# Two layers of attention and experts: input chunks in pairs, later gate set-up, group means from raw tiles, six exponential tiles

**Trace summary.** The page is one execution under the profiler, slowest core; times in us unless marked ns, Lnnn a source line. Parts: engine busy times, 40 slices in busy tenths (PEclk is TensorE's granted clock), DMA queues, the critical chain, the costliest instruction groups (busy, mean ns, idle before and its releaser), DMA issues.

```text
span 3683.8 us, 58225 instructions; the slowest of 8 cores (3642.6 to 3683.8 us)
## 1 busy us (share of the span) xinstructions
PE 3248.9 (88%) x22764; PEld 1326.7 (36%) x22764; DVE 2350.0 (64%) x4106; ACT 1953.0 (53%) x2295; POOL 35.8 (1%) x71
## 2 busy tenths in 40 slices
PE   1889989999989999978738999799999899999896
PEld 1333334444443333322323333444444433332223
DVE  2667577544657777757636665865446677777465
ACT  1688753000249899972126887520002599899611
POOL 0000000000000000000000000000000000000000
PEclk9999989999999999998869999899999999999777
DMA  6011014220000110033370000152200011101233
GB/s 147 10 28 28 25 33 83 51 46 1 1 14 22 34 29 22 19 57 68 81 182 19 26 27 22 30 92 42 46 1 1 17 27 32 26 25 26 45 66 120
DMA packets 78471, 153.79 MB, mean 42 GB/s; under 512 B 45138, under 2 KB 45266, under 8 KB 73844
## 3 DMA queue, kind: packets, MB, share of 16 engines
q0 software_dynamic: 8880, 78.79, 12.1%
q1 hardware_dynamic: 69316, 71.28, 6.4%
HBM read 209.94 MB, written 17.30 MB: 62 GB/s over the span
## 4 chain that ended last, share of the span: by engine, by line
PE 61%; DVE 16%; DMA 9%; ACT 8%; issue 4%; SPq 2%; DVEq 0%; ACTq 0%
PE ps L928 21%; PE ps L656 11%; PE ps L747 9%; PE ps L796 9%; ACT pool L1221 5%; DMA z<-pool 3%; DVE pool L1493 3%; DMA pool<-row_sums 3%; SPq L170 2%; PE ps L774 2%; PE ps L654 2%; DMA row_sums<-z 2%; PE ps L1016 2%; PE ps L645 2%; DVE pool L1510 1%
## 5 line engine op out<-in xcount | busy, mean ns | idle before, releaser
L1221 ACT ACTIVATE pool<-ps,negc 128x1024 bf16<-128x1024 f32 (+3 forms) x1664 | 1659.1, 1071 | 300.2 <-DVE pool L1493 130.4
L928 PE MATMUL ps<-pool 128*128 128x512 bf16 x4096 | 908.2, 382 | 12.1 <-DVE xres L1668 12.1
L656 PE MATMUL ps<-pool 128*64 128x512 bf16 (+1 forms) x5992 | 760.9, 343 | 10.1 <-DVE pool L1443 5.1
L747 PE MATMUL ps<-pool 64*128 64x512 bf16 (+3 forms) x3328 | 637.5, 380 | 105.7 <-ACT pool L1221 91.6
L1493 DVE TENSOR_TENSOR pool<-pool 128x1024 bf16<-128x1024 bf16 x960 | 654.6, 684 | 67.5 <-ACT pool L1221 39.1
L796 PE MATMUL ps<-pool 128*64 128x512 bf16 (+3 forms) x3328 | 661.9, 394 | 2.0 <-DVE pool L1501 1.5
L1668 DVE SCALAR_TENSOR_TENSOR xres<-ps,w,xres 128x512 f32<-128x512 f32 x512 | 378.8, 749 | 386.5 <-PE ps L928 386.4
L928 PEld LDWEIGHTS ps<-pool 128*128 128x128 bf16 x4096 | 397.2, 98 | 502.9 <-issue 26.2
L1159 ACT ACTIVATE lnv<-mv,cst 128x2 f32<-128x2 f32 x64 | 19.2, 300 | 929.0 <-DVE mv L1358 929.0
L747 PEld LDWEIGHTS ps<-pool 64*128 64x128 bf16 x3328 | 159.5, 93 | 687.1 <-ACT pool L1221 480.0
L656 PEld LDWEIGHTS ps<-pool 128*64 128x64 bf16 x5992 | 332.4, 111 | 200.4 <-issue 27.8
(11 more groups left out here) (178 smaller groups left out, 2081.1 us busy)
## 6 DMA issues: line engine op xcount, KB each, us to landing
pool<-row_sums SPq DMA_DIRECT2D x256, 128.0 KB, 2.9
pool<-w_exp POOLq DMA_DIRECT2D x16, 2048.0 KB, 16.1
xres<-x SPq DMA_DIRECT2D x16, 1024.0 KB, 43.6
out<-xres SPq DMA_DIRECT2D x16, 1024.0 KB, 5.9
pool<-w_l1qk POOLq DMA_DIRECT2D x16, 512.0 KB, 5.6
pool<-w_l0o POOLq DMA_DIRECT2D x2, 2048.0 KB, 40.0
z<-pool SPq DMA_DIRECT2D x256, 2.0 KB, 1.7
pool<-w_l1v POOLq DMA_DIRECT2D x8, 512.0 KB, 7.3
```

The source lines that it names most:

```text
L656: ins = pe.go(pe.e.matmul(out[64 * h:64 * h + 64], lhsT[:, 64 * h:64 * h + 64], rhs, start=start, stop=stop, tile_position=(0, 64 * h)))
L747: ins = pe.go(pe.e.matmul(self.bank(2 * sl + h, 512 - c0, c0), self.pl(self.kbuf(hp) + kt * 128, 128, 64 * h, 64 * h + 64), self.pl(qc + h ...
L928: ins = pe.go(pe.e.matmul(self.bank(b), self.pl(P1 + c * 2048 + t * 128, 128), self.pl(self.EXPERT_AT[ex] + c * 1024 + nh * 512, 512), sta ...
L1221: ac.go(ac.e.activation(at[:, :, c0:512], src, AF.Exp, bias=self.negc[:, hp % 2:hp % 2 + 1], scale=1.0)).then_inc(self.t_ex[L].sem)
```

**Old kernel.**

| | before |
|---|---|
| time, median of 3 runs (lowest, highest) | 3669.77 us (3663.61, 3801.67) |
| profiled execution: its time, its span | 3685.38 us, 3683.8 us |
| spans of the 8 cores | 3642.6 to 3683.8 us |
| busy share of TensorE, VectorE, ScalarE | 88%, 64%, 53% |
| chain that ended last: TensorE, VectorE, DMA, ScalarE | 61%, 16%, 9%, 8% |
| input chunk: 16 loads of 1024 KB, issue to landing (median) | 43.6 us |
| weights w_l0o: 2 loads of 2048 KB, issue to landing (median) | 40.0 us |
| 0 to 60 us: TensorE busy, DMA share in the three thirds | 0.00 us; 0.91, 1.03, 0.91 |
| 1840 to 1880 us: TensorE busy, DMA share | 1.73 us, 1.01 |
| 3560 to 3600 us (groups): TensorE, VectorE busy, granted clock | 39.93 us, 32.35 us, 0.81 |

**Task.**

```python
x = x + L0_attn(layernorm(x))     # low-rank q, k, v (256 wide), causal, 16 heads of 64
x = x + L0_ffn(layernorm(x))      # softmax gate over 8 experts, all 8 computed: w[:, e] * (x @ W[e])
x = x + L1_attn(layernorm(x))     # full attention, with its own norm and residual inside
x = x + L1_ffn(layernorm(x))
# L1_ffn: the mean of each 16 tokens is one of 128 groups
groups = h.reshape(b, 128, 16, d).mean(axis=2)          # h = layernorm(x)
scores = relu(groups @ Ws1 + bs1) @ Ws2 + bs2
sel    = groups[top 64 of softmax(scores)]              # attention among the chosen groups,
out    = zeros; out[tokens of the chosen groups] = attention(sel) @ Wo
```

**Change tried.** The input chunks of a sequence are issued so that at most two are under way, and the weight blocks wait: the first for chunk 0, the second for chunk 5, the third for the second. The constants are loaded behind the chunks, and the once-only preparation of the gate's weights runs behind VectorE's part of the first norm. In attention there are six exponential tiles in place of four; the two new ones lie in a part of the pool that is free at that time. In the group stage VectorE no longer writes a normalized tile of 1024 columns: it scales the 128 columns of the mean matrix by the reciprocal deviations of the tokens. TensorE multiplies the raw tile with that and, by one column more, the tokens' means, which are subtracted at the end. Statistics and reciprocal deviations go tile by tile, not in pairs.

```diff
@@ -113,6 +113,7 @@
 WOUT_SPLIT = 6
 LAG = 1
 SUM_LAG = 3
+RING = 6
 
 
 class Ev:
@@ -414,8 +415,8 @@
         self.u_hs, self.u_res = ev("u_hs", 8), ev("u_res", 16)
 
         self.f_wo, self.f_woa = ev("f_wo", 32), ev("f_woa", 32)
-        self.f_stat, self.f_rs = ev("f_stat", 8), ev("f_rs", 8)
-        self.f_x, self.f_g, self.f_g32 = ev("f_x", 16), ev("f_groups", 16), ev("f_g32", 1)
+        self.f_stat, self.f_rs = ev("f_stat", 16), ev("f_rs", 16)
+        self.f_wt, self.f_g, self.f_g32 = ev("f_x", 16), ev("f_groups", 16), ev("f_g32", 1)
         self.f_gt, self.f_gtv = ev("f_gt", 2), ev("f_gtv", 2)
         self.f_h, self.f_ss = ev("f_h", 1), ev("f_ss", 1)
         self.f_sb, self.f_mx, self.f_pe = ev("f_sb", 1), ev("f_mx", 1), ev("f_pexp", 1)
@@ -471,6 +472,13 @@
     @staticmethod
     def temp(L):
         return P4 if L == 0 else P2
+
+    def exps(self, L, i):
+
+        j = i % RING
+        if j < 4:
+            return P5 + j * 1024
+        return (P1 + 14336 if L == 0 else P2 + 6144) + (j - 4) * 1024
 
     def acc(self, L, r):
         return self.pl(self.temp(L) + (r % 2) * 1024, 1024)
@@ -507,15 +515,17 @@
 
     def sp_program(self, e):
         sp = Eng(self.nc, e, "sync")
-        sp.dma(self.auxf, self.d["aux_f"], self.d_auxf)
         src3 = lambda d, s: d[s].rearrange("(t p) d -> p t d", p=128)
         xr3 = self.xres.rearrange("p (t d) -> p t d", d=DM)
         for s in range(self.n_seq):
             for b in range(8):
                 sp.wait_ge(self.d_out[b], s - 1, 0)
+                if b >= 2:
+                    sp.wait_ge(self.d_x[b - 2], s, 0)
                 sp.dma(xr3[:, 2 * b:2 * b + 2],
                        src3(self.x_d, s)[:, 2 * b:2 * b + 2], self.d_x[b])
             if s == 0:
+                sp.dma(self.auxf, self.d["aux_f"], self.d_auxf)
                 sp.dma(self.vl1, self.d["v_l1"], self.d_vl1)
                 sp.dma(self.gwf, self.d["w_gate"], self.d_gwf)
                 sp.dma(self.gb, self.d["b_gate"][0].partition_broadcast(128),
@@ -560,8 +570,11 @@
         p1 = self.plan[1]
         for s in range(self.n_seq):
             po.wait_ge(self.f_s, s - 1, 31)
+            po.wait_ge(self.d_x[0], s, 0)
             po.dma(self.pl(P4, 4096), self.d["w_l0a"], self.d_w0a)
+            po.wait_ge(self.d_x[5], s, 0)
             po.dma(self.pl(P1 + 8192, 6144), self.d["w_l0b"], self.d_w0b)
+            po.wait_ge(self.d_w0b, s, 0)
             po.dma(self.pl(P2, 8192), self.d["w_l0o"], self.d_w0o)
             for ex in (0, 1, 2, 3, 6, 7, 4, 5):
                 if ex == 0:
@@ -780,7 +793,7 @@
     def pe_contexts(self, pe, s, L, i):
         plan = self.plan[L]
         hp, qb, kt, nkt, r, c0 = plan.slots[i]
-        at = P5 + (i % 4) * 1024
+        at = self.exps(L, i)
         w = 512 - c0
         pair, g = hp // 2, hp * 4 + qb
         pe.wait_ge(self.t_fe[L], s, plan.groups[("v", pair, kt - kt % 2)])
@@ -1010,14 +1023,17 @@
                           ).then_inc(self.f_wo.sem)
             t = k - 3
             if 0 <= t < NT:
-                pe.wait_ge(self.d_auxf, 0, 0)
-                pe.wait_ge(self.f_x, s, t)
+                wts = self.plf(P5 + (t % 4) * 256, 128)
+                pe.wait_ge(self.f_wt, s, t)
+                if t == 0:
+                    pe.wait_ge(self.t_ce[1], s, 31)
                 for dh in range(2):
-                    ins = pe.go(pe.e.matmul(
-                        self.bank(dh), self.auxg[:, 120 - 8 * t:248 - 8 * t],
-                        self.plf(P5 + (t % 4) * 2048 + dh * 1024, 512),
-                        start=t == 0, stop=t == NT - 1))
-                ins.then_inc(self.f_g.sem)
+                    pe.go(pe.e.matmul(self.bank(dh), wts,
+                                      self.x(t, dh * 512, 512),
+                                      start=t == 0, stop=t == NT - 1))
+                pe.go(pe.e.matmul(self.bank(4, 1), wts, self.mv[:, 2 * t:2 * t + 1],
+                                  start=t == 0, stop=t == NT - 1)
+                      ).then_inc(self.f_g.sem)
         pe.wait_ge(self.t_fe[1], s, p1.n_groups - 1)
         pe.wait_ge(self.f_g32, s, 0)
         for hh in range(2):
@@ -1209,13 +1225,14 @@
             sl = i % 2
             src = self.ps[:, 2 * sl * 512:2 * sl * 512 + 1024].rearrange(
                 "p (h c) -> p h c", h=2)[:, :, c0:512]
-            at = self.pl(P5 + (i % 4) * 1024, 1024).rearrange(
+            at = self.pl(self.exps(L, i), 1024).rearrange(
                 "p (h c) -> p h c", h=2)
-            if i >= 4:
-                ac.wait_ge(self.t_cx[L], s, i - 4)
-                run = (i - 4) - plan.slots[i - 4][2] % plan.run + 1
-                if plan.slots[i - 4][4] < 0:
-                    ac.wait_ge(self.t_ad[L], s, plan.adds[max(run, i - 4)])
+            j = i - RING
+            if j >= 0:
+                ac.wait_ge(self.t_cx[L], s, j)
+                if plan.slots[j][4] < 0:
+                    run = j - plan.slots[j][2] % plan.run + 1
+                    ac.wait_ge(self.t_ad[L], s, plan.adds[max(run, j)])
             ac.wait_ge(self.t_ng[L], s, hp)
             ac.wait_ge(self.t_sc[L], s, i)
             ac.go(ac.e.activation(at[:, :, c0:512], src, AF.Exp,
@@ -1274,9 +1291,14 @@
         gt = self.gt
         qt, kt, vg = P5 + 1024, P5 + 2048, P5 + 3072
         at, rz, o2, sq = P1, P1 + 2048, P1 + 4096, P1 + 6144
-        for g in range(8):
-            ac.wait_ge(self.f_stat, s, g)
-            self.act_rstd(ac, g, 0, self.f_rs)
+        for t in range(NT):
+            ln, rs = self.lnv[:, t:t + 1], self.rs[:, t:t + 1]
+            ac.wait_ge(self.f_stat, s, t)
+            n = ac.own(ac.e.activation(ln, self.mv[:, 2 * t + 1:2 * t + 2], AF.Ln,
+                                       bias=self.cst[:, 0:1], scale=1.0))
+            ac.after(n)
+            ac.go(ac.e.activation(rs, ln, AF.Exp, bias=0.0, scale=-0.5)
+                  ).then_inc(self.f_rs.sem)
         ac.wait_ge(self.f_mx, s, 0)
         ac.go(ac.e.activation(self.plf(sq, 128), self.bank(5, 128), AF.Exp,
                               bias=gt[:, 2:3], scale=1.0)).then_inc(self.f_pe.sem)
@@ -1319,9 +1341,10 @@
         dv.go(dv.e.memset(self.cst[:, 0:1], float(EPS))).then_inc(self.s_cst.sem)
         dv.go(dv.e.memset(self.cst[:, 1:2], float(EPS * EPS))
               ).then_inc(self.s_cst.sem)
-        self.dve_once(dv)
         for s in range(self.n_seq):
             self.dve_pre(dv, s)
+            if s == 0:
+                self.dve_once(dv)
             self.dve_attention(dv, s, 0)
             self.dve_experts(dv, s)
             self.dve_attention(dv, s, 1)
@@ -1481,9 +1504,9 @@
             return
         hp, qb, kt = plan.slots[i][0:3]
         r = plan.run_of[i]
-        acc, tile = self.acc(L, r), self.pl(P5 + (i % 4) * 1024, 1024)
+        acc, tile = self.acc(L, r), self.pl(self.exps(L, i), 1024)
         if kt % plan.run == 1:
-            first = self.pl(P5 + ((i - 1) % 4) * 1024, 1024)
+            first = self.pl(self.exps(L, i - 1), 1024)
             if r >= 2:
                 dv.wait_ge(self.t_sm[L], s, r - 2)
         else:
@@ -1750,6 +1773,20 @@
         gtb, qt, kt = P5, P5 + 1024, P5 + 2048
         rz, o2, sq = P1 + 2048, P1 + 4096, P1 + 6144
         ctg = P4 + 4096
+
+        def mean_weights(t):
+
+            if t >= 4:
+                dv.wait_ge(self.f_g, s, t - 4)
+            else:
+                dv.wait_ge(self.t_cx[1], s, p1.n - 1)
+            dv.wait_ge(self.d_auxf, 0, 0)
+            dv.wait_ge(self.f_rs, s, t)
+            dv.go(dv.e.tensor_scalar(
+                self.plf(P5 + (t % 4) * 256, 128),
+                self.auxg[:, 120 - 8 * t:248 - 8 * t], self.rs[:, t:t + 1], None,
+                ALU.mult)).then_inc(self.f_wt.sem)
+
         for k in range(NT):
             for oh in range(2):
                 dv.wait_ge(self.t_fe[1], s, p1.groups[("w", k, oh)])
@@ -1759,22 +1796,25 @@
                       ).then_inc(self.f_woa.sem)
             if k == 2:
                 self.dve_scale(dv, s, 1, 31)
-            if k % 2 == 0:
-                continue
+            b = self.bn[:, (k % 4) * 12:(k % 4) * 12 + 12]
+            dv.wait_ge(self.f_woa, s, 2 * k)
+            dv.own(dv.e.bn_stats(b[:, 0:6], self.x(k, 0, 512)))
             dv.wait_ge(self.f_woa, s, 2 * k + 1)
-            self.dve_stats(dv, k // 2, self.f_stat)
-            dv.wait_ge(self.f_rs, s, k // 2)
-            for t in (k - 1, k):
-                if t >= 4:
-                    dv.wait_ge(self.f_g, s, t - 4)
-                else:
-                    dv.wait_ge(self.t_cx[1], s, p1.n - 1)
-                self.dve_apply(dv, t, self.plf(P5 + (t % 4) * 2048, 1024), 0,
-                               self.f_x)
+            n = dv.own(dv.e.bn_stats(b[:, 6:12], self.x(k, 512, 512)))
+            if k:
+                mean_weights(k - 1)
+            dv.after(n)
+            dv.go(dv.e.bn_aggr(self.mv[:, 2 * k:2 * k + 2], b)
+                  ).then_inc(self.f_stat.sem)
```

(11 more changed lines are left out.)

**Outcome.** Faster: a run takes 2.9% less time than it did.

The changed kernel takes 3560.17 us (median of four runs; three lie between 3557.77 and 3561.32 us). The ratio to the kernel before is 0.9706, 95% interval 0.9692 to 0.9719: 2.9% faster, about 108 us. In some runs of either kernel one die had a lower clock and the time was 130 to 380 us longer; those runs are left out of all comparisons, which is why ratios and not medians are compared.

What follows compares the result with a forecast made beforehand. Openings were held to wait for loads, attention and group stages to be bound by TensorE. Terms 52 + 26 + 20, group stage net 0, gave 98 us less, taken as 95 for the clock: 3575 us, range 3543 to 3612.

Steps and rivals of the forecast that it cites:

- the group stage: Group stage: TensorE is busy; mean column costs about what single-tile tail and lighter VectorE give back, net 0.
- the chunks in pairs: Openings: chunks two at a time; in sequence 0 first pair lands near 11 us, last near 50.
- Opening of sequence 0: Head of sequence 0, where nothing is computed until input arrives: opening ends near 70 us, 52 us less.
- VectorE's first wait: Sequence 0, before: VectorE waits first for the gate row, landing last at 61.4 us; first statistics at 65.79.
- the set-up as 4 us of work: Opening of sequence 0: the once-only set-up, 4 us of VectorE, then hides behind TensorE.
- Opening of sequence 1: Head of sequence 1: projections near 1916 us in place of 1942.33, with 4 MB of stores still draining; 26 us less.
- seven others: Sequence 1, before: first chunk takes 42.37 us, its bandwidth divided among seven other chunks, stores and weights.
- Attention: Attention stages: TensorE bounds; two more tiles cover some 2 us of each lag, not the 15 us ones; 20 us less.
- That column: Group stage: mean column adds a third pair of fp32 weight loads per tile, 226 ns each, some 7 us per sequence.
- Loss to the clock: Whole kernel: a denser TensorE may lose some to its clock, so 95 us is taken in place of 98.

**Why the prediction was right in the time and wrong in one term and one reason.**

The measured 3560.17 us lie 15 us below the predicted 3575 and inside the range of 3543 to 3612. The direction and the two largest terms, the openings, were right in size. One term, the group stage, was put at nothing and came out at 16 to 18 us; and the openings were explained by the chunks in pairs, which turned out to be worth nothing.

**Main cause.** About 81 of the gained microseconds come from the openings, and there from two moves: the weights of attention 0 are held back until chunks have landed, and the gate set-up no longer stands ahead of the first norm. The kernel before with these two moves alone took 3586.79 to 3590.1 us (ratio 0.9791), with openings of 68.4 and 71.0 us against 121.6 and 98.0.

**Opening of sequence 0: forecast 52 us less, measured 54.0.** The size was right, the account only half. The prediction read VectorE's first wait, for the gate row, correctly, but counted the set-up as 4 us of work and let the pairs bring the data sooner. The first chunk was there long before; it landed at 13.3 us in the kernel before on core 4. The opening took 121.6 us before; in the changed kernel it took 110.4 with the set-up put first again, 86.3 with the weights issued at once again, and 67.6 with both moves: they need each other, and the set-up is the larger.

**Opening of sequence 1: forecast 26 us, measured 27.5.** Here the reason was wrong. The prediction said that the first chunk took 42.37 us because its bandwidth was divided among seven others, stores and weights. With all eight chunks issued at once and the weights held back the openings stayed at 69.1 and 70.5 us; with chunks in pairs and the weights at once they took 86.3 and 98.5. The seven others cost nothing, the weights the whole 27.5 us; what the stores cost was not tested. The chunks waited in line on their queue, which did not delay the first (it landed at 7.1 us with all eight issued at once, at 8.3 in pairs); the weights, on the other queue, held them up. The Trainium skill (DMA: Bandwidth & Descriptors, section "Queues, rings and completion order") says that each DMA engine takes the descriptors of one queue in order and goes round-robin between queues. The trace agrees: chunks of one queue landed in their order of issue, 2.5 to 3.6 us apart without weights, and beside the weights both queues moved as many packets (267 and 271 from 13.3 to 32.3 us), of which those of the weights are two to four times as large.

**Attention: forecast 20 us less for two more tiles, measured 20.1,** but 15.2 on cores 4 to 7, whose granted clock in the profile before was 0.957 to 0.960 where the other four had 0.947 to 0.950; with four tiles in the changed kernel the four stages took 22.2 us more. The prediction held that TensorE would get back only a little of ScalarE's 130.4 us. That was right, and a part of the reason was one that it had not named: TensorE's row sums wait for the same additions, and their wait rose from 26.8 to 69.6 us.

**Group stage: forecast net 0, measured 17.7 us less (15.7 on cores 4 to 7).** This is the step that failed. The prediction said "In the group stage TensorE is the busy engine", so that a lighter or better ordered VectorE could give back only what the mean column costs. It was read from the last stage of the slowest core, where the granted clock was 0.81 and TensorE was busy for 39.93 of 40 us. There two tiles took 8.6 us, 4.2 and 4.4, and TensorE's own work hid VectorE. Where the granted clock was 1.00 (2.4 GHz) two tiles took nearly as long, 3.52 and 4.80 us in turn, because TensorE waited for VectorE, which handled two tiles in one piece; core 4 waited 10.9 us in that stage, after the change 3.0. The slowest core's own first group stage could have shown it: there TensorE was busy for 27.78 of 30 us, at 0.89. With tiles normalized in full as before, but one at a time, the group stage took 133.3 us against 144.5 and 146.2: the order is the gain, and the raw tiles with their mean column take 3 us per sequence from it. That column was mis-sized as well: forecast at 7 us per sequence from the mean of its weight loads, it cost 0.12 us per tile, 2 us, since the loads run under the matmuls.

**Loss to the clock: 3 us were taken off the sum, none is seen.** In the two profiled executions the mean clock of cores 4 to 7 was 0.957 to 0.960 before and 0.959 to 0.966 after.

**What to carry to other kernels.**

Here loads on one queue landed in order, and pacing them gained nothing; what kept the work waiting was a large transfer in larger packets on another queue, and an instruction of an in-order engine that waited for a small row issued last (VectorE 48.6 us for 32 KB). Hold weights back until the data that starts the work has landed, and put work that nobody needs yet behind the first that somebody does. Before calling an engine the limit, look at the same loop on a core with another granted clock: a busy share near 1 at a low clock hides the wait that the other cores pay (here 3.52 and 4.80 us in turn); and when one wait is removed, look at the next reader of the same result.

**What the runs showed of the hardware.**

A 1 MB chunk landed 2.5 to 3.6 us behind the one before it when its queue had the engines for itself and the chunks had all been issued. Next to weight blocks, which are converted from fp32 to bf16 on their way, the distances grew to 19.0 us (13.3 to 32.3) and 12.3 us (32.3 to 44.6) in the kernel before: over the first of the two both queues moved as many packets (271 of weights, 267 of chunks), and those of the weights were two to four times as large. The rate of core 4 of the kernel before, 0 to 75 us in 40 slices, from the DMA view:

```profile
GB/s 0 225 225 225 265 193 168 214 188 216 223 190 210 188 201 221 192 199 179 186 179 197 236 358 315 319 343 365 334 374 249 68 0 0 0 0 0 0 0 0
```

It is about 200 GB/s until the last block of weights has landed at 44.0 us, and 315 to 374 after that, with chunks alone. The view counts a weight block by the bf16 bytes that it writes. By the fp32 bytes that it reads, twice as many, both queues together read 2 x 2.83 + 1.03 = 6.7 MB from 13.3 to 32.3 us, an estimate of 350 GB/s: the lower rate beside the weights is the way of counting, not a loss.

Two fp32 weight loads of 128 columns for a matmul of one column, 197 ns each, added only 0.12 us to a loop of 3.5 us.
